# Moving the table of experts two entries further on in its row

## Chip, core and metric

The kernel runs on one core of a Trainium2 chip. The metric is the device time of one execution in microseconds (us); three runs of the kernel before gave 231.13, 232.84 and 233.01, with a median of 232.84.

## The reference

16 sequences of 256 tokens, each token a row of 128 numbers, pass through one block:

```python
xn = _layernorm(x, axis=-1)
s = _L0_attn_ref(xn, ...)          # q and v, Haar transform along the sequence, product, inverse, output matrix
g = _silu(_L0_ffn_ref(xn, ...))    # two chosen experts in turn, each 128 -> 256 -> relu -> 128
x = x + s * g
```

In the second branch a gate picks two of 8 experts for each token. The first expert is applied to the token, half of its output is added to the token, and the second expert is applied to that sum; the two outputs are weighted, added to the token, normalized, and passed through SiLU:

```python
for i in range(TOP_K):
    eo = _selected_expert(boost, topk_idx[:, :, i], W1, b1, W2, b2)
    outs.append(eo)
    if i < TOP_K - 1:
        boost = boost + ALPHA * jax.lax.stop_gradient(eo)
fused = sum((topk_vals[:, :, i:i + 1] * outs[i] for i in range(TOP_K)))
return _layer_norm(residual + fused, ln_gamma, ln_beta)
```

## The kernel before

The 4096 tokens are 32 tiles of 128 rows. The kernel sorts them by expert: GpSimd (POOL) scatters each tile's rows to a table in DRAM (`rows1`), at places that VectorE (DVE) has worked out from the gate. There every expert has a region of its own. Then come two **passes**, one for each of the two experts of a token. A pass walks over `EXPERT_TILES` = 39 tiles of 128 sorted rows (32 - 1 + 8, since each region may end in a tile that is not full). Which rows a tile holds and which expert it belongs to is known only at run time, so VectorE writes two tables of integers in one partition of on-chip memory: `table_row` (the first row of each tile) and `table_expert` (its expert). Each is a row of K * `TABLE` = 96 entries of 4 bytes, of which a pass k uses entries 48k to 48k + 38. In the built program `table_row` begins at byte 143,296 of its partition and `table_expert` at byte 143,680, both multiples of 64.

A tile t of a pass goes through these steps:

- SyncE (SP) loads its 128 rows into `row_in[t % 8]` (L389); it reads `table_row`.
- TensorE (PE) transposes them (L584, `turn_rows`).
- ScalarE (ACT) copies the expert's first matrix and bias into `w1[t % 4]` (L749), two tiles ahead; it reads `table_expert`. It also copies the transposed rows to `et` (L751).
- TensorE multiplies by the first matrix (L591, `layer1`), ScalarE applies relu into `hid` (L758).
- TensorE multiplies by the second matrix (L601, `layer2`) and adds the bias (L603); both are addressed by the expert, so it reads `table_expert` as well.
- VectorE adds and weights the result into `row_out[t % 8]` (L1017 to L1022 in the first pass; L1037 to L1068 with a normalization, for which ScalarE takes a square root at L766, in the second).
- GpSimd scatters the 128 rows to their places (L445): to `rows2`, from which the second pass reads, or to `z_by_token`.

The second pass cannot load rows before every scatter of the first has landed. Behind the second pass z is read back by token, passed through SiLU, multiplied by the attention branch and stored. The attention branch fills the time before the first pass, between the passes and at the end.

Each engine runs its instructions in program order, and a wait holds up what is queued behind it on that engine. The tiles of a pass are a loop of 8 tiles a turn (`RING`), with the first and last ones written out. At the first use in a turn, one instruction reads the entries of that turn into registers of the engine's sequencer:

```python
_, values = nc.values_load_multi_w_load_instructions(
    table[0:1, bass.ds(first + k * width, n)], engines=[eng.engine], min_val=0, max_val=top,
```

The profile shows it as TENSOR_LOAD at L301. `first` and `n` follow from the calls of `entries` and `tiles`. For pass 0 (pass 1 adds 48 to each position):

| engine, table | ahead of the loop | in the loop, turns i = 0 to 3 | behind the loop |
|---|---|---|---|
| SP, `table_row` | 8 from entry 0 | 8 from entry 8 + 8i (i = 0 to 2) | 7 from entry 32 |
| PE, `table_expert` | 4 from entry 0 | 8 from entry 2 + 8i | 5 from entry 34 |
| ACT, `table_expert` | 6 from entry 0 | 8 from entry 6 + 8i | 1 from entry 38 |

```python
turned(t + 2, (j + 2) % RING, expert())          # ACT, step
layer2(t - 1, (j - 1) % RING, expert())          # PE, step
```

The place on PE in the program before, first pass, start of the loop (w_3 is `w1[3]`, w_sb is `w2`; ISA rows are computations with registers):

```order
133 L591 MATMUL bank<-et,w_3 128x128 [waits p0_et_sbuf]
134 L591 MATMUL bank<-et,w_3 128x128
135 L583 ISA
136 L584 MATMUL bank<-consts_sb,row_in 128x128 [waits p0_rows_in_5]
137 L301 ISA
138 L301 TENSOR_LOAD table_expert
139 L596 REGISTER_ALU
140 L598 REGISTER_ALU [waits p0_hid_sbuf]
141 L601 ISA [waits p0_o_read]
142 L601 MATMUL bank<-w_sb,hid 128x128
```

The changed program has the same instructions in the same order here. On every engine the order is that of before, but for two computations with registers (one on PE, one on ACT) that stand by themselves instead of within their neighbours.

Of the kernel before, what the change touches and what calls it, by code (L numbers as in the profile page):

```python
# [27 lines left out]
EXPERT_TILES = TILES - 1 + E  # L28
# [9 lines left out]
GATE_FROM = 6  # L38
LN_GROUPS = ((0, 1), (1, 2), (2, GROUPS))
TABLE = 48  # L40
W1_COLS = H + 2
ROW1 = P + 4
ROW2 = 2 * P + 2
# [42 lines left out]
def build(nc, io, out):  # L86
    ctx = ExitStack()
    with ctx:
        def sb(name, shape, dt=F32):
            return ctx.enter_context(nc.sbuf_tensor(name, shape, dt))  # L90
# [33 lines left out]
        w2 = sb("w2_sb", [P, E * 2 * P])  # L124
        w1_all = sb("w1_all", [P, E * W1_COLS])
        w1 = [sb(f"w1_{j}", [P, W1_COLS]) for j in range(4)]
        b2_row = sb("b2_row", [E, P])
# [19 lines left out]
        top = sb("top", [P, GT, 8])  # L147
# [23 lines left out]
        t_row = sb("t_row", [1, K, EXPERT_TILES])  # L171
        table_row = sb("table_row", [1, K * TABLE], I32)
        table_expert = sb("table_expert", [1, K * TABLE], I32)
        pad_at = sb("pad_at", [1, K * E], I32)
# [122 lines left out]
        def entries(eng, table, k, first, n):  # L297

            top = (E - 1) if table is table_expert else E * REG
            width = E if table is pad_at else TABLE  # L300
            _, values = nc.values_load_multi_w_load_instructions(  # L301
                table[0:1, bass.ds(first + k * width, n)], engines=[eng.engine], min_val=0, max_val=top,
                skip_runtime_bounds_check_because="VectorE clamps every entry to this range")
            return values

        def fill(eng, k, dst, pad, done):

            for at in entries(eng, pad_at, k, 0, E):
                eng.dma_start(dst[bass.ds(at, P), :], pad[:, :]).then_inc(done, 16)

        def tiles(eng, first, end, step, table=None, k=0, ahead=0):

            def turn(t0, i, n):
                loaded = []

                def entry(j):
                    if not loaded:
                        loaded.extend(entries(eng, table, k, t0 + ahead, n))  # L320
                    return loaded[j]

                for j in range(n):
                    step(t0 + j, i + (first + j) // RING, (first + j) % RING, lambda j=j: entry(j))

            loops = (end - first) // RING
            with eng.Fori(0, loops) as i:
                turn(i * RING + first, i, RING)
            rest = first + loops * RING
            if rest < end:  # L330
                turn(rest, loops, end - rest)
# [19 lines left out]
        def _(sp):  # L351
# [7 lines left out]
            for dst, src in loads:  # L359
# [4 lines left out]
                    (w1_all[:, :].rearrange("p (e h) -> p e h", e=E)[:, :, 0:H], io["w1"].rearrange("e p h -> p e h")),  # L364
                    (w1_all[:, :].rearrange("p (e h) -> p e h", e=E)[:, :, H:W1_COLS], io["b1"]),
                    (pad1[:, :], io["pad1"]), (pad2[:, :], io["pad2"])]
# [18 lines left out]
            for ps in passes:  # L385
                src, width = (rows1_dram, ROW1) if ps.k == 0 else (rows2_dram, ROW2)

                def load_rows(t, turn, j, row):
                    sp.dma_start(row_in[j][:, 0:width], src[bass.ds(row, P), :]).then_inc(ps.rows_in[j], 16)  # L389

                sp.wait_ge(table_done, ps.k + 1)
                first = entries(sp, table_row, ps.k, 0, RING)
                if ps.k == 0:

                    for g in range(GROUPS):
                        sp.wait_ge(sent[g], 16 * GT)
                    sp.wait_ge(pads1, 16 * (E + 1))
                else:
                    for j in range(RING):  # L400
                        sp.wait_ge(passes[0].sent[j], 16 * len(range(j, EXPERT_TILES, RING)))
                    sp.wait_ge(pads2, 16 * (E + 1))
                    sp.wait_ge(passes[0].row_read, EXPERT_TILES)
                for t, row in enumerate(first):
                    load_rows(t, 0, t, row)

                def step(t, turn, j, row):
                    row = row()
                    sp.wait_ge(ps.row_read, t - RING + 1)
                    load_rows(t, turn, j, row)  # L410

                tiles(sp, RING, EXPERT_TILES, step, table_row, ps.k)
# [231 lines left out]
        def _(act):  # L644
# [100 lines left out]
            for ps in passes:  # L745
                def turned(t, j, expert):

                    act.activation(w1[j % 4][:, :], w1_all[:, bass.ds(expert * W1_COLS, W1_COLS)], ACT.Copy)  # L749
                    act.wait_ge(ps.et_psum, t + 1)  # L750
# [59 lines left out]
        def _(dve):  # L810
# [100 lines left out]
            def table_next(ins):  # L911

                table_steps[0] += 1
                ins.then_inc(table_step, 1)
                dve.wait_ge(table_step, table_steps[0])
# [18 lines left out]
            def tile_table(k):  # L934

                shape = [1, EXPERT_TILES, E]
                nt = n_tiles[:, k * E:(k + 1) * E]
                it = iota_t[0:1, :]
                table_next(dve.tensor_tensor(past[:, k], it[:, :, None].to_broadcast(shape),  # L940
                                             ends[:, k:k + 1, :].to_broadcast(shape), ALU.is_ge))
                dve.tensor_reduce(t_expert[:, k, :], past[:, k], AX_X, ALU.add)
                table_next(dve.tensor_tensor(past_n[:, k], past[:, k], nt[:, None, :].to_broadcast(shape), ALU.mult))
                table_next(dve.tensor_reduce(t_start[:, k, :], past_n[:, k], AX_X, ALU.add))
                table_next(dve.scalar_tensor_tensor(t_row[:, k, :], t_expert[:, k, :], float(REG // P), it,
                                                    ALU.mult, ALU.add))
                table_next(dve.tensor_tensor(t_row[:, k, :], t_row[:, k, :], t_start[:, k, :], ALU.subtract))
                at = slice(k * TABLE, k * TABLE + EXPERT_TILES)
                dve.tensor_scalar(table_row[:, at], t_row[:, k, :], float(P), float(E * REG), ALU.mult, ALU.min)
                dve.tensor_scalar(table_expert[:, at], t_expert[:, k, :], float(E - 1), None, ALU.min)\  # L950
                    .then_inc(table_done, 1)

# [49 lines left out]
            tile_counts()  # L1002
            attention(1)
            tile_table(0)
            for n in range(2, BEFORE):
                attention(n)
            tile_table(1)

# [123 lines left out]
```

## Time and profile before

| what | value |
|---|---|
| runs, median (lowest to highest) | 232.84 us (231.13 to 233.01) |
| profiled execution, first to last instruction (span) | 229.6 us |
| PE, ACT, DVE, POOL busy, share of the span | 77%, 59%, 59%, 51% |
| scatters of the first pass (L445), first to last start | 69.69 to 129.89 us |
| scatters of the second pass (L445), first to last start | 144.32 to 204.38 us |
| mean granted TensorE clock, share of full speed | 0.865 |

The profile holds one execution, and its own time is known as its span; the runs lie 1.5 to 3.4 us above that span, which is the start and end that the trace does not cover. No engine is busy all the time, so the shares of the whole span do not say what bounds the kernel: the two passes have to be looked at by themselves.

### The profile page before, as it was taken

What the parts mean: (1) busy time and instruction counts of PE and PEld (TensorE: products, weight loads), DVE (VectorE), ACT (ScalarE), POOL (GpSimd) and SP (SyncE); (2) the same over time, 40 slices, a digit from 0 to 9 for tenths busy, and PEclk for the clock granted to TensorE, in tenths of its full rate; (3) what the DMA queues carried; (4) which work ended last, traced back from release to release, by engine and by line L of the source; (5) the groups of instructions that cost most, each with busy time, mean ns of one, the idle gap of its engine ahead of it and who ended that gap; (6) DMA issues with size and microseconds to landing.
All of it is one profiled execution on the core that took longest, in us unless ns stands there. A gap on an engine that the chain in (4) does not pass through costs nothing.

```text
span 229.6 us, 5269 instructions
## 1 busy us (share of the span) xinstructions
PE 175.8 (77%) x1134; PEld 143.7 (63%) x1135; DVE 134.8 (59%) x731; ACT 136.1 (59%) x455; POOL 117.9 (51%) x124
## 2 busy tenths in 40 slices
PE   7846789999387968697897859868889698895800
PEld 2545689766076957686797449757779687652400
DVE  3898952775614434245355405867949577944890
ACT  2577832455255948569297537785929578684510
POOL 1005777777305656646366600575746557663730
PEclk9979655899859999889799967999979799999755
DMA  7996111157133444425242062353434433107951
GB/s 206 287 288 174 53 63 47 63 167 220 43 87 84 133 127 116 144 71 139 81 116 90 9 178 51 107 154 86 134 103 113 124 103 85 34 0 230 274 180 49
DMA packets 34871, 27.64 MB, mean 120 GB/s; under 512 B 5638, under 2 KB 32147, under 8 KB 34854
## 3 DMA queue, kind: packets, MB, share of 16 engines
q1 hardware_dynamic: 29750, 18.41, 30.7%
q0 software_dynamic: 4144, 8.50, 10.7%
q10 hardware_dynamic: 960, 0.55, 0.8%
q8 instruction: 5, 0.08, 0.2%
q14 instruction: 12, 0.10, 0.1%
HBM read 15.05 MB, written 13.77 MB: 125 GB/s over the span
## 4 chain that ended last, share of the span: by engine, by line
PE 25%; issue 24%; ACT 14%; DVE 13%; POOL 9%; DMA 7%; ACTq 3%; SPq 1%; POOLq 0%; DVEq 0%
PE bank L591 12%; PE bank L601 8%; POOL rows L435 7%; ACT hid L758 7%; ACT et L751 3%; DVE stats L817 3%; PE bank L584 2%; DMA row_in<-rows 2%; ACTq L301 2%; PE bank L537 1%; DMA x<-in_query 1%; DMA z<-z_by_token 1%; ACT w L749 1%; DVE moments L821 1%; DVE rows L836 1%
## 5 line engine op out<-in xcount | busy, mean ns | idle before, releaser
L601 PE MATMUL bank<-w_sb,hid 128*128 x312 | 54.9, 303 | 12.6 <-issue 11.7
L758 ACT ACTIVATE hid<-bank,w 128x128 f32<-128x128 f32 x156 | 50.0, 383 | 24.3 <-PE bank L591 24.0
L591 PE MATMUL bank<-et,w 128*128 128x128 f32 x312 | 58.1, 314 | 7.7 <-ACT et L751 7.5
L445 POOL DMA_INDIRECT z_by_token<-row_out,place x39 | 38.9, 998 | 35.6 <-DVE row_out L1060 25.0
L601 PEld LDWEIGHTS bank<-w_sb,hid 128*128 128x128 f32 x312 | 45.0, 208 | 16.7 <-issue 16.0
L445 POOL DMA_INDIRECT rows<-row_out,place x39 | 37.9, 972 | 32.7 <-DVE row_out L1022 27.9
L591 PEld LDWEIGHTS bank<-et,w 128*128 128x128 f32 x312 | 46.5, 214 | 12.1 <-ACT et L751 9.9
L435 POOL DMA_INDIRECT rows<-rows,slot x32 | 31.4, 980 | 27.4 <-DVE slot L890 18.2
L749 ACT ACTIVATE w<-w_all 128x258 f32 x78 | 34.3, 440 | 11.9 <-issue 11.9
L584 PE MATMUL bank<-consts_sb,row_in 128*128 128x128 f32 x78 | 23.4, 300 | 7.4 <-DMA row_in<-rows 7.3
L751 ACT ACTIVATE et<-bank 128x128 f32<-128x128 f32 x78 | 23.1, 296 | 9.1 <-PE bank L584 9.0
L1017 DVE CAST place<-row_in 128x1 int32<-128x1 f32 x39 | 6.0, 154 | 37.6 <-PE bank L603 37.4
L1037 DVE SCALAR_TENSOR_TENSOR res<-bank,row_in 128x128 f32<-128x128 f32 x39 | 13.1, 335 | 19.3 <-PE bank L603 19.2
L584 PEld LDWEIGHTS bank<-consts_sb,row_in 128*128 128x128 f32 x78 | 12.2, 156 | 9.7 <-DMA row_in<-rows 9.7
L603 PE MATMUL bank<-b_sb,ones 128*128 x78 | 18.0, 231 | 0.0
L766 ACT ACTIVATE std<-mv,eps_col 128x1 f32<-128x1 f32 x39 | 13.2, 338 | 2.1 <-DVE mv L1045 2.1
L1020 DVE SCALAR_TENSOR_TENSOR row_out<-bank,row_in 128x128 f32<-128x128 f32 x39 | 13.3, 342 | 0.0
L1060 DVE SCALAR_TENSOR_TENSOR row_out<-cent,rstd,vectors_bc 128x128 f32<-128x128 f32 x39 | 13.1, 337 | 0.2
L1050 DVE SCALAR_TENSOR_TENSOR cent<-res,mv,vectors_bc 128x128 f32<-128x128 f32 x39 | 13.0, 334 | 0.0
L678 ACT ACTIVATE hx<-bank 128x512 f32<-128x512 f32 x8 | 4.8, 595 | 13.7 <-PE bank L489 13.6
L537 PE MATMUL bank<-y_sb,haar_t_sb 128*128 128x512 f32 x16 | 10.0, 707 | 3.2 <-ACT y_sb L706 3.2
L529 PEld LDWEIGHTS bank<-wo,prod 128*128 128x128 f32 x64 | 8.9, 203 | 4.8 <-issue 3.3
(111 smaller groups left out, 283.2 us busy)
## 6 DMA issues: line engine op xcount, KB each, us to landing
row_in<-rows SPq DMA_DIRECT2D x39, 129.0 KB, 2.1
row_in<-rows SPq DMA_DIRECT2D x39, 66.0 KB, 1.9
z<-z_by_token SPq DMA_DIRECT2D x8, 256.0 KB, 4.8
out<-z SPq DMA_DIRECT2D x8, 256.0 KB, 2.2
x<-in_query SPq DMA_DIRECT2D x3, 512.0 KB, 7.2
rows<-pad_sb SPq DMA_DIRECT2D x9, 129.0 KB, 3.1
w_all<-in_w SPq DMA_DIRECT2D x1, 1024.0 KB, 8.6
rows<-row_out,place POOLq DMA_INDIRECT x39, 2.7
```

Source lines behind the costliest of these rows:

```text
L435: pool.indirect_dma_start(out=rows1_dram[:, :], out_offset=bass.IndirectOffsetOnAxis(ap=slot1[g][:, t:t + 1], axis=0), in_=rows[g][:, t, : ...
L445: pool.indirect_dma_start(out=dst[:, :], out_offset=bass.IndirectOffsetOnAxis(ap=place[j][:, 0:1], axis=0), in_=row_out[j][:, 0:width], in ...
L584: pe.transpose(ps_t[j % 2][:, 0:P], row_in[j][:, 0:P], ident[:, :]).then_inc(ps.et_psum, 1)
L591: mm = pe.matmul(cols(ps_h[j % 2], c), cols(w1[j % 4], c), et[j % 2][:, :], start=True, stop=True)
L601: pe.matmul(o, cols(hid[j % 2], c), w2[:, bass.ds(expert * 2 * P + c * P, P)], start=(c == 0), stop=False)
L603: pe.matmul(o, ones[:, :], b2[:, bass.ds(expert * P, P)], start=False, stop=True).then_inc(ps.o_psum, 1)
L749: act.activation(w1[j % 4][:, :], w1_all[:, bass.ds(expert * W1_COLS, W1_COLS)], ACT.Copy)
L751: act.activation(et[j % 2][:, :], ps_t[j % 2][:, 0:P], ACT.Copy).then_inc(ps.et_sbuf, 1)
L758: ins = act.activation(cols(hid[j % 2], c), cols(ps_h[j % 2], c), ACT.Relu, bias=w1[j % 4][:, H + c:H + c + 1])
L766: act.activation(std2[j % 2][:, :], mv2[j % 2][:, 1:2], ACT.Sqrt, bias=eps_col[:, 0:1])\
L1020: dve.scalar_tensor_tensor(b[:, P:2 * P], eo, a[:, P + 1:P + 2], a[:, 0:P], ALU.mult, ALU.add)\
L1037: dve.scalar_tensor_tensor(res[c][:, :], ps_o[c][:, 0:P], row_in[j][:, 2 * P:2 * P + 1], row_in[j][:, P:2 * P], ALU.mult, ALU.add).then_in ...
```

## The change

`table_expert` is written and read two entries further on: pass k uses entries 48k + 2 to 48k + 40. `table_row` and `pad_at` stay. Both tables have the same size and address as before.

```diff
 TABLE = 48
+LEAD = 2
...
             width = E if table is pad_at else TABLE
+            lead = LEAD if table is table_expert else 0
             _, values = nc.values_load_multi_w_load_instructions(
-                table[0:1, bass.ds(first + k * width, n)], engines=[eng.engine], min_val=0, max_val=top,
+                table[0:1, bass.ds(first + k * width + lead, n)], engines=[eng.engine], min_val=0, max_val=top,
...
                 dve.tensor_scalar(table_row[:, at], t_row[:, k, :], float(P), float(E * REG), ALU.mult, ALU.min)
+                at = slice(k * TABLE + LEAD, k * TABLE + LEAD + EXPERT_TILES)
                 dve.tensor_scalar(table_expert[:, at], t_expert[:, k, :], float(E - 1), None, ALU.min)\
                     .then_inc(table_done, 1)
```

The loads of `table_expert` then begin here (pass 0): PE at entry 2 (4 entries), 4 + 8i (8), 36 (5); ACT at entry 2 (6), 8 + 8i (8), 40 (1).

## Rows read from the trace of the kernel before

**Rows 1.** Page, part 4: shares of the chain that ended last, by engine.
```profile
PE 25%; issue 24%; ACT 14%; DVE 13%; POOL 9%; DMA 7%; ACTq 3%; SPq 1%; POOLq 0%; DVEq 0%
```
**Rows 2.** Line L301, whole span: count, ns min/median/max, first and last start.
```profile
L301 ACTq TENSOR_LOAD <-table_expert x12: 287/1759/1977, 57.5 to 195.1; - x12
L301 PEldq TENSOR_LOAD <-table_expert x12: 339/1962/2249, 58.4 to 191.9; - x12
L301 SPq TENSOR_LOAD <-table_row x10: 525/568/972, 54.7 to 178.1; - x10
```
**Rows 3.** Line L301, 151 to 158 us: one loop turn of the second pass.
```profile
L301 PEldq TENSOR_LOAD <-table_expert x1: 2112/2112/2112, 152.1 to 152.1; - x1
...
L301 ACTq TENSOR_LOAD <-table_expert x1: 1762/1762/1762, 156.1 to 156.1; - x1
```
**Rows 4.** Timeline of PE, second pass: start, us, instructions, idle before and releaser.
```profile
154.57 0.71 PE L601 MATMUL bank<-w_sb,hid 128*128 x4 [1.92 <-issue]
...
158.59 0.71 PE L591 MATMUL bank<-et,w 128*128 128x128 f32 x4 [1.03 <-ACT et L751]
...
168.30 1.17 PE L591 MATMUL bank<-et,w 128*128 128x128 f32 x4
```
**Rows 5.** Timeline of ACT, same turn.
```profile
157.95 0.42 ACT L749 ACTIVATE w<-w_all 128x258 f32 x1 [1.38 <-issue]
```
**Rows 6.** Timeline of POOL: scatters of both passes.
```profile
69.69 0.97 POOL L445 DMA_INDIRECT rows<-row_out,place  x1 [9.45 <-DVE row_out L1022]
...
80.58 0.97 POOL L445 DMA_INDIRECT rows<-row_out,place  x1 [0.30 <-DVE row_out L1022]
81.86 0.97 POOL L445 DMA_INDIRECT rows<-row_out,place  x1 [0.30 <-DVE row_out L1022]
...
129.89 0.97 POOL L445 DMA_INDIRECT rows<-row_out,place  x1 [0.31 <-issue]
144.32 1.14 POOL L445 DMA_INDIRECT z_by_token<-row_out,place  x1 [13.46 <-DVE row_out L1060]
...
204.38 0.97 POOL L445 DMA_INDIRECT z_by_token<-row_out,place  x1 [0.30 <-issue]
```
**Rows 7.** Line L301, 119 to 124 us: the loads behind the first pass's loop.
```profile
L301 PEldq TENSOR_LOAD <-table_expert x1: 1414/1414/1414, 120.1 to 120.1; - x1
L301 ACTq TENSOR_LOAD <-table_expert x1: 287/287/287, 123.4 to 123.4; - x1
```
**Rows 8.** Line L301, 129 to 135 us: the loads ahead of the second pass's loop.
```profile
L301 ACTq TENSOR_LOAD <-table_expert x1: 764/764/764, 129.9 to 129.9; - x1
L301 PEldq TENSOR_LOAD <-table_expert x1: 339/339/339, 130.7 to 130.7; - x1
```
**Rows 9.** Line L301, 106 to 113 us: SP's load of 7 entries.
```profile
L301 SPq TENSOR_LOAD <-table_row x1: 942/942/942, 106.1 to 106.1; - x1
```
**Rows 10.** Timeline of PE, start of the second pass.
```profile
134.47 0.48 PE L584 MATMUL bank<-consts_sb,row_in 128*128 128x128 f32 x1 [2.68 <-DMA row_in<-rows]
```
**Rows 11.** Timeline of ACT, start of the second pass.
```profile
134.99 0.28 ACT L751 ACTIVATE et<-bank 128x128 f32<-128x128 f32 x1 [3.80 <-PE bank L584]
```
**Rows 12.** Timeline of PE, two neighbouring tiles of the first pass.
```profile
78.49 0.66 PE L591 MATMUL bank<-et,w 128*128 128x128 f32 x4
...
79.60 0.66 PE L591 MATMUL bank<-et,w 128*128 128x128 f32 x4
```
**Rows 13.** Timeline of ACT, two neighbouring tiles of the second pass.
```profile
149.02 0.68 ACT L758 ACTIVATE hid<-bank,w 128x128 f32<-128x128 f32 x2
...
150.18 0.70 ACT L758 ACTIVATE hid<-bank,w 128x128 f32<-128x128 f32 x2
```
**Rows 14.** Page, part 5: the second pass's scatters (busy, mean ns, idle before).
```profile
L445 POOL DMA_INDIRECT z_by_token<-row_out,place x39 | 38.9, 998 | 35.6 <-DVE row_out L1060 25.0
```
**Rows 15.** Busy time by stage: window, its us, busy us (instructions), granted clock, DMA.
```profile
core 0: us, PE busy (x) PEld busy (x) DVE busy (x) ACT busy (x) POOL busy (x), PEclk, DMA share, GB/s
152.00:165.00 13.00, 10.05 (x81) 8.94 (x82) 9.66 (x57) 9.55 (x42) 8.19 (x9) 1.00 0.44 122
165.00:178.70 13.70, 11.77 (x82) 10.57 (x83) 10.00 (x59) 9.68 (x42) 7.96 (x9) 0.88 0.42 114
```

## The prediction

> **What bounds the kernel now.** I read the page's chain of waits first: a quarter of the span is "issue", time in which the last chain waits for nothing that the profile shows [rows 1]. The line that loads table entries shows what hides there: ACT and PE each run 12 loads of the experts, most of them 1.8 to 2.2 us long, while SP's loads of the other table take about 0.55 us [rows 2]. Then one loop turn on the timelines. PE's load runs from 152.1 for 2.11 us [rows 3]; PE has emptied its queue by 152.65 and starts the second layer at 154.57, after 1.92 us of "issue" [rows 4], 0.36 us behind the load's end. Four us later ACT's load takes 1.76 us [rows 3]; the copy of w1 behind it starts after 1.38 us idle [rows 5], and PE waits 1.03 us for ACT [rows 4]. So a turn of 8 tiles holds about 3 us in which PE stands still for loads, and there are four such turns in each pass.
>
> Next, what would be late if these stops went. Without them PE needs 1.11 us a tile (79.60 - 78.49) [rows 12], and ACT in the second pass 1.16 us (150.18 - 149.02) [rows 13]. GpSimd's scatters follow each other at 1.28 us when rows are ready (81.86 - 80.58), 0.97 us of work and 0.30 us between [rows 6]. That is the slowest pace of the three, yet GpSimd now runs its 38 steps of the first pass in 60.2 us (129.89 - 69.69), 1.58 us each, and those of the second in 60.06 us [rows 6]. The pass ends with the last scatter. So a pass is bound by the stops of PE and ACT now, and by GpSimd soon after.
>
> **The write and the program.** VectorE writes the same 39 entries at another place with the same instruction: nothing. Two register computations more in the sequencers lie beside matrix work of 1.11 us a tile: nothing.
>
> **The price of a load by its position.** The rows sort the loads by where they start. ACT reads one entry in 0.287 us [rows 7] and 8 entries from 6 + 8i in 1.762 us [rows 3]: 0.211 us for each further one. PE reads 4 entries from entry 48 in 0.339 us [rows 8], but 5 from entry 34 in 1.414 us [rows 7]: one entry more cannot cost that, the start must. SP reads 8 entries from a multiple of 8 in as little as 0.525 us [rows 2], and 7 in 0.942 us [rows 9]: fewer entries for more time. ACT's 6 from entry 48 take 0.764 us [rows 8]. All this fits one rule of my own: entries are fetched in fours when a four starts at a multiple of four entries, and singly otherwise, at about 0.21 us a fetch. It gives 2 fetches for SP's 8 and 4 for its 7 (0.525 + 2 x 0.211 = 0.947, seen 0.942), 3 for ACT's 6 (0.287 + 2 x 0.211 = 0.709, seen 0.764), 1 for PE's 4, and 8 for the loop loads of PE and ACT. It is not engine or loop that decides, since PE's fast and slow loads of 4 and 5 both stand outside a loop.
>
> **What each load becomes.** ACT's loop loads start at 8 + 8i: 2 fetches, 0.287 + 0.211 = 0.50 us instead of 1.76. PE's start at 4 + 8i: 0.339 + 0.211 = 0.55 us instead of about 2. No row starts four past a multiple of 8; bounds are 0.55 us and, if that start does not count, the present 2 us. I take 0.55, because the second half of SP's 8 entries lies just there, and 0.525 us leaves no room for four single fetches. PE's load of 5 behind the loop falls to about 0.55 us. The first loads get worse: PE's 4 entries from entry 2 become 4 fetches (0.339 + 3 x 0.211 = 0.97 us, 0.63 more), ACT's 6 become 6 (1.34 us, 0.58 more). These are hidden: behind them PE waits 2.68 us for rows [rows 10] and ACT 3.80 us for PE [rows 11] at the second pass, and more at the first. Without that cover they would cost 0.6 us a pass. SP's loads and its queue stay as they are.
>
> **What goes from the path.** After the change PE's pause shrinks to the load's 0.55 us and the 0.36 us behind it, less the 0.55 us of work that PE still has queued then (152.65 - 152.1): about 0.4 us a turn. ACT's becomes 1.38 - 1.26 = 0.1 us, and PE's wait of 1.03 us for ACT goes. A turn then needs 8 x 1.11 + 0.4 = 9.3 us on PE, at most 8 x 1.16 + 0.5 = 9.8 us with ACT in the second pass, against 8 x 1.28 = 10.2 us on GpSimd. **GpSimd is next**, with little idle time left, and it takes back part of what the loads give.
>
> First pass: 38 x 1.28 = 48.6 us instead of 60.2, a gain of 11.6 us. At its start no tiles are waiting for GpSimd, so I leave 0.6 us for the first turn's pauses: 11.0 us. Second pass: scatters take 0.998 us in the mean [rows 14], so 38 x 1.30 = 49.4 us instead of 60.06, 10.7 us, less 0.4 us: 10.3 us. Both ends carry on undiminished, since the next stage waits for the last scatter in both. Sum 21.3 us: the span goes from 229.6 to 208.3 us. The median lies 3.2 us above the span, and nothing around it changes, so **the forecast is 211.5 us**. The least it can be is both passes at 1.28 us a tile without loss, 11.6 + 11.4 = 23 us or 209.8; with the scatter of runs (the lowest was 1.7 us under the median) 208.5. Its own upper end is 217, a quarter of the gain lost to pauses that the turn by turn sum misses.
>
> **Rivals.** First, position makes no difference and the load costs by the entry. For it: 1.762 us for 8 and 0.287 us for 1. Against it: 0.525 us for 8 [rows 2] and 0.339 us for 4 [rows 8]. Loop loads stay near 2 us, the passes stay, and the time is 232.8 us. This is what the Trainium skill says (Runtime: NRT & Kernel Launch, section Instruction fetch mechanics): a tensor load of registers costs about 200 ns per register, even in bulk; by it 8 registers take 1.6 us wherever they lie, and the sum would be zero instead of 21.3 us. The trace agrees with it on loads that start off a multiple of four and contradicts it on the others.
>
> Second, only ACT's loads gain, because a load must start at a multiple of 8 entries. All fast loads seen do start there, which speaks for it; the price of the second four speaks against. PE's pause of 1.92 us stays and its wait of 1.03 us for ACT goes, 8 times in all: 8.2 us, 224.6 us.
>
> Third, GpSimd does not hold its pace when it is fed without pause. In the second pass some scatters take longer, as the first with 1.14 us [rows 6]; if all did, at 1.44 us a tile, each pass would take 54.7 us and the two would gain 10.9 us: 221.9 us. Against it: 0.97 us at the steady stretches.
>
> Fourth, **slower**: TensorE at its lower level. Behind a pause of PE a stretch shows a granted clock of 0.88 instead of 1.00 [rows 15], and there a first layer takes 1.17 us instead of 0.66 [rows 4, 12], that is, a tile 1.11 x 1.17 / 0.66 = 1.97 us at 1.2 instead of 2.4 GHz. If PE, held to GpSimd's pace and idle a little in every tile, stayed at the lower level through one pass, that pass would take 38 x 1.97 = 74.9 us, 14.7 more than now, while the other gains 11: 236.5 us. It decides from 44% of the tiles at that level ((1.58 - 1.28) / (1.97 - 1.28)). Against it: from 152 to 165 us the clock stayed at 1.00 with PE busy 10.05 of 13 us [rows 15], and 1.11 in 1.28 us is busier than that.
>
> **How the numbers follow.** Forecast 0.72, no effect of position 0.07, only ACT 0.10, slower scatters 0.08, lower clock 0.03. The likeliest case gives 211.5 us. Its own range of 208.5 to 217 is stretched to 222, so that it takes in the slower scatters and what lies between; the case of ACT alone, no effect and the lower clock are left out, 2 in 10. About 1% (2.3 us) is what a measurement of this kernel can tell from no change. The first three gainful cases are faster by more than that: 0.72 + 0.10 + 0.08 = 0.90; within 1%: 0.07; slower: 0.03.
>
> **What would show it.** In the changed kernel's rows of the load line, ACT's and PE's 8 loop loads should stand near 0.50 and 0.55 us, ACT's first ones near 1.3 and PE's near 1.0, SP's as now. "Issue" ahead of the second layer should fall under half a us, ACT's wait for its load nearly vanish, and each pass's 39 scatters fit in 49 to 50 us with gaps of 0.30. The chain should run through GpSimd's scatters. I am wrong if PE's loads stay at 2 us, or if GpSimd still idles by the microsecond in every turn: then another wait has taken the place, on the rows that come in or on the ring of 8 outgoing tiles.

## The result, and the profile after

| | kernel before | changed kernel |
|---|---|---|
| median of five runs each, same chip | 232.84 us | 208.06 us |
| ratio, 95% interval | | 0.895 (0.890 to 0.901) |
| profiled execution: span | 229.6 us | 207.8 us, its own time 209.67 us |

The kernel became 10.5% faster. The forecast of 211.5 us was 3.4 us too high, and the time lies 0.44 us under the low end of its range. Ratios, here and below, are taken over the fast runs of each kernel alone, so they need not be the quotient of the medians.

First the shares of the chain that ended last, by engine, of the changed kernel (page, part 4), against [rows 1].

```profile
PE 50%; DVE 15%; issue 11%; DMA 8%; POOL 7%; ACT 5%; SPq 1%; POOLq 0%; ACTq 0%; DVEq 0%
```

"Issue" fell from 24% to 11%, and PE doubled its share. GpSimd did not take the lead in it: its instructions have only 7% of the chain. That alone does not say whether it paces the passes; the experiments have to. Next the line that loads entries (now L303), whole span: count, ns min/median/max, first and last start, against [rows 2].

```profile
L303 ACTq TENSOR_LOAD <-table_expert x12: 291/554/1603, 58.5 to 173.0; - x12
L303 PEldq TENSOR_LOAD <-table_expert x12: 591/610/1328, 59.4 to 170.5; - x12
L303 SPq TENSOR_LOAD <-table_row x10: 526/537/1228, 55.8 to 160.0; - x10
```

The medians of ACT and PE fell to 0.55 and 0.61 us; their maxima are now the first loads, which the change made worse. SP's median stayed. The timeline of PE in one turn of the second pass (start, us, instructions, idle before and releaser) shows what is left of the pause in [rows 4]:

```profile
150.71 0.27 PE L586 MATMUL bank<-consts_sb,row_in 128*128 128x128 f32 x1
151.37 0.71 PE L603 MATMUL bank<-w_sb,hid 128*128 x4 [0.38 <-issue]
...
154.19 0.70 PE L593 MATMUL bank<-et,w 128*128 128x128 f32 x4
```

1.92 us of "issue" ahead of the second layer became 0.38. ACT's load of this turn begins at 152.87; the first layer behind it, at 154.19, starts without idle time, where PE waited 1.03 us for ACT before. On ACT's timeline the copy of w1 behind the load of one turn earlier waits 0.17 us instead of the 1.38 of [rows 5]:

```profile
143.28 0.42 ACT L751 ACTIVATE w<-w_all 128x258 f32 x1 [0.17 <-issue]
```

GpSimd's timeline, its scatters (now L447), against [rows 6]:

```profile
70.19 0.97 POOL L447 DMA_INDIRECT rows<-row_out,place  x1 [9.42 <-DVE row_out L1025]
72.31 0.97 POOL L447 DMA_INDIRECT rows<-row_out,place  x1 [1.15 <-DVE row_out L1025]
73.59 0.97 POOL L447 DMA_INDIRECT rows<-row_out,place  x1 [0.30 <-issue]
...
119.59 0.97 POOL L447 DMA_INDIRECT rows<-row_out,place  x1 [0.30 <-issue]
132.93 1.14 POOL L447 DMA_INDIRECT z_by_token<-row_out,place  x1 [12.36 <-DVE row_out L1063]
134.37 0.97 POOL L447 DMA_INDIRECT z_by_token<-row_out,place  x1 [0.30 <-issue]
...
143.89 1.16 POOL L447 DMA_INDIRECT z_by_token<-row_out,place  x1 [0.88 <-DVE row_out L1063]
...
182.53 0.97 POOL L447 DMA_INDIRECT z_by_token<-row_out,place  x1 [0.30 <-issue]
```

The first scatter still waits for the pass to fill and the second one loses 0.85 us; from 72.31 to 119.59 us there is one scatter every 1.28 us. The gap of 0.30 us between them is GpSimd's own, as it was where rows were ready in [rows 6]. The second pass loses time almost only at 143.89 and behind its first scatter. The page's groups of part 5 (busy, mean ns of one, idle before and what ended most of it) say that the scatters did not become longer, with 0.985 us against the 0.998 of [rows 14]:

```profile
L603 PE MATMUL bank<-w_sb,hid 128*128 x312 | 51.5, 289 | 3.4 <-ACT hid L760 1.6
L447 POOL DMA_INDIRECT z_by_token<-row_out,place x39 | 38.4, 985 | 24.5 <-DVE row_out L1063 19.0
```

PE's idle time ahead of the second layers is 3.4 us in the whole program now; before it was 12.6:

```profile
L601 PE MATMUL bank<-w_sb,hid 128*128 x312 | 54.9, 303 | 12.6 <-issue 11.7
```

And TensorE stayed at its upper level in the passes, but for the first tiles of each (granted clock 0.50 from 64 to 70 us and 0.60 from 124 to 130), as the windows (us, busy us and instructions by engine, granted clock) show:

```profile
core 0: us, PE busy (x) PEld busy (x) DVE busy (x) ACT busy (x) POOL busy (x), PEclk, DMA share, GB/s
100.00:110.00 10.00, 9.30 (x81) 8.72 (x80) 5.75 (x35) 8.81 (x33) 7.56 (x9) 1.00 0.52 149
150.00:160.00 10.00, 9.61 (x80) 8.76 (x79) 9.41 (x56) 9.32 (x41) 7.56 (x9) 1.00 0.57 152
```

That was not so before, where it was at its lower level for part of several turns. Two windows of the kernel before:

```profile
90.00:100.00 10.00, 8.09 (x58) 7.64 (x56) 3.85 (x23) 5.73 (x21) 5.83 (x6) 0.83 0.40 112
180.00:190.00 10.00, 8.79 (x59) 8.12 (x60) 6.41 (x36) 6.00 (x26) 5.20 (x6) 0.83 0.38 106
```

So the gain is not the pauses alone: matrix work of several tiles became faster with them. How much of the gain that is was not measured by itself.

From the first and last scatters the two profiled executions can be compared stretch by stretch, with the forecast's terms beside them:

| stretch, us | before | after | gain | forecast |
|---|---|---|---|---|
| up to the first scatter of the first pass | 69.69 | 70.19 | -0.50 | 0 |
| first pass, first to last scatter | 60.20 | 49.40 | 10.80 | 11.0 |
| from there to the first scatter of the second pass | 14.43 | 13.34 | 1.09 | 0 |
| second pass | 60.06 | 49.60 | 10.46 | 10.3 |
| rest of the span | 25.22 | 25.27 | -0.05 | 0 |
| span | 229.6 | 207.8 | 21.8 | 21.3 |

One term is missing from the forecast, the stretch between the passes. The loop's first load of PE stands there, ahead of the second layer of tile 2. First PE's loads around that place in the kernel before, then in the changed one:

```profile
L301 PEldq TENSOR_LOAD <-table_expert x1: 1941/1941/1941, 139.2 to 139.2; - x1
```

```profile
L303 PEldq TENSOR_LOAD <-table_expert x1: 597/597/597, 128.8 to 128.8; - x1
```

And PE's timeline from the first layer of tile 2 to its second layer, again before and after:

```profile
138.57 1.17 PE L591 MATMUL bank<-et,w 128*128 128x128 f32 x4
...
141.09 0.27 PE L584 MATMUL bank<-consts_sb,row_in 128*128 128x128 f32 x1
141.52 0.71 PE L601 MATMUL bank<-w_sb,hid 128*128 x4 [0.17 <-issue]
```

```profile
124.17 0.48 PE L586 MATMUL bank<-consts_sb,row_in 128*128 128x128 f32 x1 [4.34 <-DMA row_in<-rows]
...
128.27 0.90 PE L593 MATMUL bank<-et,w 128*128 128x128 f32 x4
...
130.12 0.27 PE L586 MATMUL bank<-consts_sb,row_in 128*128 128x128 f32 x1
130.23 0.61 PE L603 MATMUL bank<-w_sb,hid 128*128 x4
```

PE begins the pass at 134.47 in the one [rows 10] and at 124.17 in the other; the load begins 4.7 and 4.6 us later. Before, it ended at 141.1 and the layer started 0.4 us behind it, 7.05 us after PE's begin. After, the load is over by 129.4 and the layer starts 6.06 us after PE's begin. That is 0.99 of the 1.09 us. It has two parts. After the change the layer follows the start of the transposition ahead of it by 0.11 us, before by 0.43: 0.32 us in which the load held it up. The other 0.67 us are the work ahead of it, which took longer before, since TensorE reached its upper level later there: the first layer of tile 2 starts 4.10 us after PE's begin in both and takes 1.17 us before and 0.90 after. The shorter load alone would have given 0.32 us. The earlier rise alone would not have given the whole either: in lead4 (below) the first layer of tile 2 takes 0.90 us too, the load 1.94, and the second layer of tile 2 stands 6.70 us after PE's begin.

### The profile page after: what moved, and what is told of

Read it like the earlier page. It is cut to its first block, busy times and chain, and to the rows that moved or that the text cites. A ratio compares the mean times of both kernels' runs of the same rounds, so it can differ in the third digit from the quotient of the medians.

```text
span 207.8 us, 5269 instructions
## 1 busy us (share of the span) xinstructions
PE 169.5 (82%) x1134; PEld 138.1 (66%) x1135; DVE 133.7 (64%) x731; ACT 135.7 (65%) x455; POOL 117.2 (56%) x124
## 4 chain that ended last, share of the span: by engine, by line
PE 50%; DVE 15%; issue 11%; DMA 8%; POOL 7%; ACT 5%; SPq 1%; POOLq 0%; ACTq 0%; DVEq 0%
PE bank L593 18%; PE bank L603 16%; PE bank L586 4%; POOL rows L437 4%; PE bank L480 3%; DVE stats L819 3%; PE bank L539 2%; DMA row_in<-rows 2%; PE bank L605 2%; POOL z_by_token L447 2%; DVE top_at L852 2%; DMA x<-in_query 2%; ACT hid L760 2%; DMA z<-z_by_token 2%; POOL rows L447 2%
## 5 line engine op out<-in xcount | busy, mean ns | idle before, releaser
L593 PE MATMUL bank<-et,w 128*128 128x128 f32 x312 | 54.9, 301 | 0.7 <-issue 0.7
L603 PE MATMUL bank<-w_sb,hid 128*128 x312 | 51.5, 289 | 3.4 <-ACT hid L760 1.6
L447 POOL DMA_INDIRECT z_by_token<-row_out,place x39 | 38.4, 985 | 24.5 <-DVE row_out L1063 19.0
L447 POOL DMA_INDIRECT rows<-row_out,place x39 | 37.9, 973 | 21.9 <-DVE row_out L1025 16.4
L603 PEld LDWEIGHTS bank<-w_sb,hid 128*128 128x128 f32 x312 | 42.2, 196 | 6.9 <-issue 6.3
L593 PEld LDWEIGHTS bank<-et,w 128*128 128x128 f32 x312 | 43.5, 202 | 3.4 <-issue 1.8
L586 PE MATMUL bank<-consts_sb,row_in 128*128 128x128 f32 x78 | 22.9, 293 | 8.8 <-DMA row_in<-rows 8.7
L1040 DVE SCALAR_TENSOR_TENSOR res<-bank,row_in 128x128 f32<-128x128 f32 x39 | 12.9, 330 | 11.3 <-PE bank L605 11.3
L586 PEld LDWEIGHTS bank<-consts_sb,row_in 128*128 128x128 f32 x78 | 11.8, 151 | 11.2 <-DMA row_in<-rows 11.2
L605 PE MATMUL bank<-b_sb,ones 128*128 x78 | 17.4, 223 | 0.0
L539 PE MATMUL bank<-y_sb,haar_t_sb 128*128 128x512 f32 x16 | 10.9, 769 | 3.5 <-ACT y_sb L708 3.5
L1023 DVE SCALAR_TENSOR_TENSOR row_out<-bank,row_in 128x128 f32<-128x128 f32 x39 | 13.3, 342 | 0.0
L1053 DVE SCALAR_TENSOR_TENSOR cent<-res,mv,vectors_bc 128x128 f32<-128x128 f32 x39 | 12.9, 332 | 0.0
```

The lines of the kernel that those rows point to most:

```text
L447: pool.indirect_dma_start(out=dst[:, :], out_offset=bass.IndirectOffsetOnAxis(ap=place[j][:, 0:1], axis=0), in_=row_out[j][:, 0:width], in ...
L539: pe.matmul(ps_s[:, :], haar_t[:, :], y_sb[n % 2][:, :], start=True, stop=True).then_inc(s_psum, 1)
L586: pe.transpose(ps_t[j % 2][:, 0:P], row_in[j][:, 0:P], ident[:, :]).then_inc(ps.et_psum, 1)
L593: mm = pe.matmul(cols(ps_h[j % 2], c), cols(w1[j % 4], c), et[j % 2][:, :], start=True, stop=True)
L603: pe.matmul(o, cols(hid[j % 2], c), w2[:, bass.ds(expert * 2 * P + c * P, P)], start=(c == 0), stop=False)
L605: pe.matmul(o, ones[:, :], b2[:, bass.ds(expert * P, P)], start=False, stop=True).then_inc(ps.o_psum, 1)
```

## The experiments

They ran in three groups, each on one chip beside runs of the kernel before; its medians there were 230.31 (probe, lead4, lead6, act_only), 230.85 (pe_only, pool_before, pool_after) and 230.37 us (the others). Each ratio is taken within its group.

**The price of a load by start and length (probe).** ACT makes 26 more loads at the end of the program, when the tiles are done; each is followed by a small copy that uses its last entry.

```diff
+            probes = [(o, 8) for o in range(9)] + [(0, n) for n in range(1, 8)] \
+                + [(4, 4), (2, 4), (8, 4), (12, 4), (14, 4), (1, 7), (2, 6), (3, 5), (4, 5), (12, 8)]
+            for i, (o, n) in enumerate(probes):
+                value = entries(act, table_expert, 0, 16 + o - LEAD, n)[-1]
+                act.activation(probed[:, i:i + 1], w1_all[:, bass.ds(value, 1)], ACT.Copy)
```

> The changed kernel with 26 more loads of table_expert on ScalarE behind all of its work, each of n entries from a stated entry, so only the durations of those loads count and the span grows by them. Rule of fours (each four entries of a load are one fetch if that four starts at a multiple of four entries, else four fetches; 0.08 + 0.21 us a fetch): 8 entries from 16, 20, 24, 28 about 0.5 us; 8 entries from 17, 18, 19, 21, 22, 23 about 1.76; 4 entries from 16, 20, 24, 28 about 0.29; 4 from 18 and 30 about 0.92; from 16: 1, 2, 3, 4, 5, 6, 7 entries 0.29, 0.50, 0.71, 0.29, 0.50, 0.71, 0.92. Rival, fast only from a multiple of 8: 8 from 20 and 28 about 1.76, 4 from 20 about 0.92. Rival, price by the entry alone: 8 entries 1.6 to 1.8 everywhere.

The added loads by themselves (line L304 of the probe, ACT's queue; one row per load). The rows are, in order: 8 entries from entry 16, 8 from 18, 8 from 20, 4 from 16, 4 from 20, 4 from 30, 5 from 19.

```profile
L304 ACTq TENSOR_LOAD <-table_expert x1: 556/556/556, 196.3 to 196.3; - x1
...
L304 ACTq TENSOR_LOAD <-table_expert x1: 1767/1767/1767, 199.3 to 199.3; - x1
...
L304 ACTq TENSOR_LOAD <-table_expert x1: 551/551/551, 204.0 to 204.0; - x1
...
L304 ACTq TENSOR_LOAD <-table_expert x1: 313/313/313, 213.2 to 213.2; - x1
...
L304 ACTq TENSOR_LOAD <-table_expert x1: 317/317/317, 216.3 to 216.3; - x1
...
L304 ACTq TENSOR_LOAD <-table_expert x1: 913/913/913, 218.7 to 218.7; - x1
...
L304 ACTq TENSOR_LOAD <-table_expert x1: 1126/1126/1126, 222.9 to 222.9; - x1
```

On ACT, eight entries cost 0.55 us from 16, 20, 24 and 28, and 1.77 us or more from the six other starts between 16 and 24. From 16, lengths 1 to 7 cost 0.29, 0.49, 0.70, 0.31, 0.56, 0.77 and 0.97 us: a full four counts as one fetch, what remains is fetched singly at 0.21 us. A multiple of four is enough; a multiple of 8 is not needed. The rule has one more side, which the forecast did not need: a load does not search for a good place within itself. Eight entries from 18 contain the aligned four from 20 and still cost eight fetches; 5 from 19 cost five. Price by entry alone falls, and so does the rule that needs a multiple of 8. (The profiled execution of this kernel spans 226.2 us, with the added loads at its end; the time says nothing else.)

**The same change with other distances (lead4, lead6).** Only the constant differs. With 4 the loop loads start at 6 + 8i (PE) and 10 + 8i (ACT), with 6 at 8 + 8i and 12 + 8i.

```diff
-LEAD = 2
+LEAD = 4
```

> The table four entries further on instead of two: PE's loop loads start at 6 + 8i, ScalarE's at 10 + 8i, no multiple of four; the first loads start at 4. Rule of fours: all loop loads back to 1.8 to 2.2 us, time back to 232 to 234 us (ratio 1.00). Rival, any move of the table helps (other bytes of the partition, away from its neighbour table): 208 us.

```diff
-LEAD = 2
+LEAD = 6
```

> The table six entries further on: PE's loop loads start at 8 + 8i, ScalarE's at 12 + 8i, so the two have changed places; the first loads start at 6. Rule of fours: loop loads near 0.55 and 0.6 us as in the changed kernel, time 207 to 210 us (ratio 0.89 to 0.90). Rival, a multiple of 8 is what counts for ScalarE or PE: one of the two stays near 1.8 to 2.0 us and the time lies at 213 to 225 us.

lead4: 230.60 us, ratio 1.002 (0.997 to 1.008). Its loads of ACT and PE on the load line, whole span:

```profile
L303 ACTq TENSOR_LOAD <-table_expert x12: 286/1741/1997, 58.5 to 193.4; - x12
L303 PEldq TENSOR_LOAD <-table_expert x12: 340/1950/2402, 59.5 to 190.3; - x12
```

lead6: 210.37 us, ratio 0.915 (0.905 to 0.925), a little above what was expected. The same line:

```profile
L303 ACTq TENSOR_LOAD <-table_expert x12: 291/564/1567, 60.8 to 173.5; - x12
L303 PEldq TENSOR_LOAD <-table_expert x12: 588/605/1293, 61.8 to 171.0; - x12
```

Moving the table is not what pays: moved by 4 it gives nothing. Only the starts of the loop loads decide. In lead6 the two engines have changed parts (PE starts at a multiple of 8, ACT four past one), and both are fast.

**One engine at a time (act_only, pe_only).** A second copy of the table lies at the old place, and one engine reads that. VectorE writes 39 entries more in each pass.

```diff
+        table_plain = sb("table_plain", [1, K * TABLE], I32)
...
+            if table is table_expert and eng is nc.tensor:
+                table = table_plain
...
+                dve.tensor_scalar(table_plain[:, at], t_expert[:, k, :], float(E - 1), None, ALU.min)
```

In pe_only the condition names the other engine:

```diff
-            if table is table_expert and eng is nc.tensor:
+            if table is table_expert and eng is nc.scalar:
```

> Two tables of experts: ScalarE reads the one that is two entries further on, PE the one at the old place (VectorE writes one table more in each pass, 0.17 us). ScalarE's loop loads near 0.55 us, PE's near 2 us. Forecast from the turn: 8 x 1.11 + 1.92 = 10.8 us on PE against 12.67 before and 10.2 on GpSimd, so some 15 us gained, 217 us; by the prediction's rival, which took only the 1.03 us wait out of each turn, 224.6. If ScalarE's loads hold the whole gain: 208.

> Two tables of experts: PE reads the one that is two entries further on, ScalarE the one at the old place. PE's loop loads near 0.6 us, ScalarE's 1.76. The turn: 9.3 us on PE and 1.03 us of its wait for ScalarE, 10.3 us, against 10.2 on GpSimd: 209 to 213 us, nearly the whole gain. If the two gains simply added up to 24.8 us with each its share, this and the kernel in which only ScalarE's loads gain would sum to 24.8; if GpSimd cuts them off, they sum to more.

act_only: 223.54 us, ratio 0.975 (0.965 to 0.984); passes of 56.3 and 55.1 us. PE's timeline behind one load, first pass:

```profile
94.24 0.81 PE L606 MATMUL bank<-w_sb,hid 128*128 x4 [2.05 <-issue]
94.84 0.31 PE L608 MATMUL bank<-b_sb,ones 128*128 x1
94.94 1.17 PE L596 MATMUL bank<-et,w 128*128 128x128 f32 x4
```

and the window that follows it:

```profile
95.00:107.00 12.00, 10.07 (x77) 9.65 (x75) 6.06 (x32) 8.84 (x32) 7.00 (x8) 0.87 0.42 114
```

PE's pause stays whole, and behind it TensorE falls to its lower level for some tiles: the first layer takes 1.17 us instead of 0.66. The estimate of 217 us, made from one turn, was missed; that the lower level is what it lacked fits these rows but was not tried by itself. The rival's 224.6 us for a change that reaches only ACT is 1.1 us off (it is 8.2 us of gain, where the ratio, 2.5%, makes about 5.8 us).

pe_only: 218.19 us, ratio 0.949 (0.941 to 0.956); passes of 52.7 and 53.8 us. PE's timeline, then ACT's, around one of ACT's loads:

```profile
98.12 0.71 PE L596 MATMUL bank<-et,w 128*128 128x128 f32 x4 [1.32 <-ACT et L756]
```

```profile
97.48 0.42 ACT L754 ACTIVATE w<-w_all 128x258 f32 x1 [1.66 <-issue]
```

Without its own pause PE runs into ACT's, 1.32 us instead of 1.03. A turn (from PE's load at 81.66 to that at 92.86) takes 11.2 us, that is 1.40 us a tile, so GpSimd is not yet the slowest. This run was expected at 209 to 213 us, which was wrong: the turn was estimated at 10.3 us. ACT's pause costs PE 1.49 us in it (the second layers at 84.96 and 87.56 are 2.60 us apart, where a tile takes 1.11) and not 1.03, and PE's own shorter load about 0.65 us and not 0.4. By the ratios the two gains are 2.5% and 5.1%, together 7.7%, and both loads together give 8.5% (lead6) to 9.0% (lead2_again): within the intervals the parts add up, and ACT's third of the gain is not covered by PE's.

**Is GpSimd the bound now? (pool_before, pool_after, then more_before, more_after).** A memset on GpSimd ahead of each scatter lengthens its step and touches nothing that others wait for. In the first pair it is 128x64, in the second 128x256. "before" is the old table, "after" the moved one.

```diff
+        idle = sb("idle", [P, 64])
+        idle_done = [sem("idle_done_0"), sem("idle_done_1")]
...
+                if ps.k:
+                    pool.wait_ge(idle_done[0], EXPERT_TILES + 1)
+                pool.sem_inc(idle_done[ps.k], 1)
...
+                    pool.wait_ge(idle_done[ps.k], t + 1)
                     pool.sem_inc(ps.scattering, 1)
...
+                    pool.memset(idle[:, :], 0.0).then_inc(idle_done[ps.k], 1)
```

```diff
-        idle = sb("idle", [P, 64])
+        idle = sb("idle", [P, 256])
```

> The kernel before with one more instruction on GpSimd ahead of each scatter of the passes (a memset of 128x64 in a spare tile, with a wait for the memset before it), 78 in all, some 0.2 us each. Theory (PE's and ScalarE's stops bind, GpSimd idles 11.6 us in each pass): less than half of the 78 x 0.2 = 16 us shows, 234 to 240 us. Rival (GpSimd bound already): 248.

> The changed kernel with the same extra instruction on GpSimd. Theory (GpSimd binds both passes now): nearly all of the 16 us shows, 222 to 226 us. Rival (PE or the rows that come in bind now): under 5 us shows, 208 to 213 us.

pool_before: 230.89 us, ratio 1.003 (0.999 to 1.008). pool_after: 210.70 us, 0.920 (0.914 to 0.927). Nothing can be concluded from this pair: the step did not get longer. GpSimd's timeline in pool_after:

```profile
89.21 0.97 POOL L454 DMA_INDIRECT rows<-row_out,place  x1 [0.16 <-issue]
90.17 0.18 POOL L453 MEMSET idle<- 128x64 f32 x1
90.51 0.97 POOL L454 DMA_INDIRECT rows<-row_out,place  x1 [0.16 <-issue]
```

From scatter to scatter it is 1.30 us: the memset lies in the gap of 0.30 us that was there anyway. So I took a longer one.

> The kernel before with a longer extra instruction on GpSimd ahead of each scatter (a memset of 128x256; that of 128x64 hid in the 0.30 us between scatters and lengthened the step by 0.02 us only, so it told nothing). The step should grow by 0.1 to 0.2 us, to 1.40 to 1.45. Theory (PE's and ScalarE's stops bind at 1.58 us a tile, GpSimd catches up between them): 0 to 4 us slower. Rival (GpSimd bound already): 8 to 13 us slower.

> The changed kernel with the same longer instruction. Theory (GpSimd's step of 1.28 us binds the passes): 76 steps by 0.12 to 0.17 us, 9 to 13 us slower than the changed kernel. Rival (PE's pace or the rows that come in bind): under 4 us slower.

GpSimd's timeline in more_after:

```profile
91.27 0.97 POOL L454 DMA_INDIRECT rows<-row_out,place  x1 [0.16 <-issue]
92.24 0.33 POOL L453 MEMSET idle<- 128x256 f32 x1
92.73 0.97 POOL L454 DMA_INDIRECT rows<-row_out,place  x1 [0.16 <-issue]
```

Now the step is 1.46 us, 0.18 more than 1.28. more_after: 223.46 us, ratio 0.971 (0.964 to 0.978), against 209.37 us of the same kernel without the memset in the same group (lead2_again, below). The 14.1 us agree with 76 steps of 0.18 us, 13.7 (9 to 13 were expected, for a step less lengthened). more_before: 234.31 us, ratio 1.020 (1.013 to 1.026), only 3.9 us more, a little over a quarter of that. In the profiled executions its passes take 60.50 and 60.57 us, 0.8 us more than before in all; the rest of that difference lies outside the passes. So after the change nearly every microsecond of GpSimd's step lands in the time, and before it about a quarter did by the times, and less by the passes: GpSimd is the bound after the change, and was not before. One other way for the memset to act can be excluded: in more_after VectorE's small copy into `row_out` became longer, 0.25 instead of 0.18 us in the mean, but GpSimd did not wait for it. Its steps in the first pass are 1.46 to 1.47 us from the second on, and 0.16 to 0.17 us lie ahead of almost every scatter.

**The changed kernel and lead6 side by side (lead2_again, lead6_again).** lead6 had a ratio of 0.915 where the change had 0.895, on different chips; no edit is new here.

> The changed kernel once more, beside the next one on the same chip. Its ratio was 0.895 with the median span 1.6 us under the profiled one. If chips differ, it stands within 0.5% of the table moved by six here; if the position 4 + 8i or the first loads matter, it stands 1 to 2% under it. A profile with a span near 206 us would show in which stage the 1.6 us lie.

> The table moved by six, as before, beside the changed kernel on the same chip. Rule of fours: both within 0.5% of each other. Rival: a load that starts at an odd multiple of four costs PE or ScalarE something that the durations do not show; 1 to 2% apart.

lead2_again: 209.37 us, ratio 0.910 (0.904 to 0.916). lead6_again: 210.02 us, 0.914 (0.909 to 0.919). The two agree. The changed kernel itself gained 24.8 us from median to median where the result was taken and 21.0 here, with ratios whose intervals do not overlap; so the difference between 0.895 and 0.915 does not belong to the distance 2 or 6. Passes of lead2_again: 48.62 and 49.28 us, with 12.88 us between.

No experiment points to a kernel faster than the changed one: distances 2 and 6 give the same, and what binds the passes now is GpSimd's step, which this table does not touch.

## Why the prediction was right, and where its number was not

**The price of a load by its position** was right, and this is shown: the probe gives 0.55 us for 8 entries from a multiple of four and 1.77 us from elsewhere, and 0.21 us a fetch, as read from seven loads of before. ACT's loop loads were forecast at 0.50 us and measured at 0.55, PE's at 0.55 and measured at 0.60. The open point, whether a start four past a multiple of 8 is fast, was decided by SP's 0.525 us for 8 entries [rows 2], and rightly. The sentence of the Trainium skill that the first rival rested on (Runtime: NRT & Kernel Launch, section Instruction fetch mechanics, about 200 ns a register even in bulk) stands on a page that speaks of registers which the runtime loads from HBM (section The launch sequence), while these tables lie in on-chip memory. The probe agrees with it on the misaligned loads, at 0.21 us an entry, and not on the aligned ones, with 8 registers in 0.55 us.

**The first loads stay hidden**: right. They became longer (up to 1.60 us on ACT, 1.33 on PE), and behind them PE still waits 4.34 us for rows at the second pass (the row of 124.17 above), ACT 4.85 us for PE:

```profile
124.69 0.28 ACT L753 ACTIVATE et<-bank 128x128 f32<-128x128 f32 x1 [4.85 <-PE bank L586]
```

**What goes from the path**: right in mechanism and size. PE's pause was forecast at 0.4 us (0.38), ACT's at 0.1 (0.17), PE's wait for ACT at nothing. Where a pause went, no other wait of its size took its place.

**"GpSimd is next"**: right; the profile showed it as a steady 1.28 us a tile, and more_after shows that it binds. The rival of slower scatters fell with the mean of 0.985 us, and that of a lower clock with a granted clock of 1.00 in the passes. Passes of 49.40 and 49.60 us against 49.2 and 49.8 forecast, the start allowances included. These allowances (0.6 and 0.4 us) are not a property of the kernel: in this execution the second scatter lost 0.85 us, in lead2_again the first pass took 38 times 1.28 us and nothing more. One sign that the prediction named did not come: the chain was to run through GpSimd's scatters, and they have 7% of it. The profile names VectorE's row as the releaser of many scatters whose gap is no longer than the usual 0.30 us, so its chain leads away from GpSimd there; that GpSimd binds is shown by more_after and not by the chain.

**"Both ends carry on undiminished"** is the first step that failed, by 1.1 us. I put the stretch between the passes at nothing: I counted the turns of the two passes and forgot that a turn's load can stand ahead of the tile that the first scatter waits for. 0.99 of the 1.09 us lie ahead of the second layer of tile 2: the load itself held it up by 0.32 us, and 0.67 us are matrix work that ran at the lower level for longer before. The other profiles agree in part. The stretch is 14.1 to 14.7 us in the five profiled kernels whose PE loads take about 1.95 us (before, lead4, act_only, pool_before, more_before) and 12.9 to 13.3 us in seven where they take about 0.6 us (after, lead6, lead2_again, lead6_again, pe_only, pool_after, more_after). pe_only has the short stretch and act_only the long one, which points to PE's load and not to ACT's. But the probe, the changed kernel with loads added behind its tiles, has 14.36 us with a load of 0.59:

```profile
126.19 0.47 PE L587 MATMUL bank<-consts_sb,row_in 128*128 128x128 f32 x1 [0.61 <-DMA row_in<-rows]
...
129.55 1.17 PE L594 MATMUL bank<-et,w 128*128 128x128 f32 x4
...
132.17 0.61 PE L604 MATMUL bank<-w_sb,hid 128*128 x4
```

There the second tile's rows came late and the first layer of tile 2 still took 1.17 us, and the second layer of tile 2 stands 7.06 us after PE's begin (125.11) without any wait for the load. So late rows and a late rise of the clock can cost in this stretch what the long load costs, and how much of the 1.1 us belongs to the change is not shown closer than 0.3 to 1.0 us.

**"The median lies 3.2 us above the span, and nothing around it changes"** is the second, and the larger. What lies around the span is the difference of time and span in one and the same execution: 209.67 - 207.8 = 1.87 us here, and 1.8 to 2.9 us in every run that has both. (The range of 1.5 to 3.4 us given with the profile before compared the span of one execution with the times of others.) So the profile of before belongs to an execution of about 229.6 + 1.9 = 231.5 us (worked out from that), and the remaining 1.3 us of the 3.2 were how far that execution was below the median. I carried this difference over as if it were a part of the kernel. With 1.9 and the 1.1 us from above, the sum would have been 208.3 - 1.1 + 1.9 = 209.1 us, against 209.67 us of the profiled execution. The low end of the range came out of the same two terms: both passes without loss would give 229.6 - 23 - 1.1 + 1.9 = 207.4 us, and not 209.8. It also has a slip of its own, since 209.8 - 1.7 is 208.1 and not 208.5.

**What stays open.** From profile to profile the gain is 21.8 us, and the sum of the terms accounts for it; from median to median it is 24.8 us where the result was taken and 19.9 to 21.0 us in the later groups. Both kernels differ between the groups: the kernel before has a median of 232.84 us there and 230.31 to 230.85 us later, the changed kernel 208.06 there and 209.37 us later. Three of the five runs of the changed kernel have spans of 206.0 to 206.2 us with a mean granted clock of 0.89 to 0.90, against 0.867 in the profiled one; none of the three was traced. But lead2_again, the same kernel on another chip, has a profile with a span of 205.9 us, at a mean clock of 0.874, and shows where such a difference can lie. Of its 1.9 us against the profile after, 0.78 us lie in the first pass, whose second scatter does not wait there, 0.46 between the passes, 0.32 in the second pass and 0.34 at the two ends. Of the 3.4 us by which the forecast was too high, 1.3 are the term around the span, 0.5 the stretches of the span (1.1 between the passes, less 0.6 elsewhere), and 1.6 lie between the profiled execution (207.8 us) and the span of the median run (206.2 us), for which the forecast had no term. Why the chip of the result should give the change 3 us more than another is not known.

## What to carry to other kernels

Where an engine's registers are loaded from a table inside a loop, sort the loads in the trace by where they start before costing them by their length, and place the table so that the loads in the loop start at a multiple of four entries (of 4 bytes, in a table that itself began at a multiple of 64 bytes here); loads at the edge may be the bad ones if something hides them. When a stop goes, ask first which pace is the next slowest and by how much (here 1.28 us a tile against 1.58), and look for the stop also in the fill of each pass, where slow matrix work may hide it. Compare a sum of terms with the time of the execution that was profiled, and treat the distance from there to the median as scatter of runs, not as a term.

## What the runs showed of the hardware that was not expected

- On ACT a load is not split at the next multiple of four: 8 entries from entry 18 cost 1.77 us, 5 from 19 cost 1.13 us, 5 from 20 cost 0.56 us. Of the six misaligned loads of 8 entries in the probe three took 1.77 us, two 2.0 and 2.2 us and one 2.76 us; why was not looked into.
- Between two scatters of GpSimd lie 0.30 us of its own, in which a memset of 0.18 us costs 0.02 us; one of 0.33 us costs 0.18 us.
- A load in front of matrix work can cost PE more than its duration: in act_only TensorE was at its lower level behind a pause of 2.05 us, with a first layer at 1.17 instead of 0.66 us. Not every pause did this: behind that of 1.92 us in [rows 4] the second layer took 0.71 us, and the granted clock was 1.00 from 152 to 165 us [rows 15].
